# A rotation layer with the QR row product first and its matrices in both partition halves, and weights split by ScalarE and VectorE

## The diff under test

In the QR loop the row product is issued before the dot products, as soon as the first third of the columns is updated, and VectorE's chain loses the product of sign and norm and the row copy. The exponential's matrices lie in both partition halves, four batches in each, so that every elementwise operation covers 128 partitions and half the columns, and the products of the two halves alternate. A conditioning piece is no longer one of twelve: the four quarters go to four column strips in three steps for each layer, at steps 15, 24 and 33. The rounds of the inverse overlap squaring and multiplication. The application of the rotation is unrolled and pipelined over four pairs of batches, reads x without a copy, and the first layer norm is placed inside it. GpSimd keeps only the first attention split; ScalarE rounds and VectorE subtracts the others, six MLP pieces in the attention stage of each layer and three attention pieces in the MLP passes before layers two and three.

```diff
-ADA_AT = (13, 28, 50)
-assert SQUARES + SQUARINGS <= D and ADA_AT[-1] + 14 <= D
+ADA_AT = (15, 24, 33)
+ADA_OUT, ADA_TAILS, ADA_T = 3, 7, 8
+X_AT = (58, 59)
+HB = B // 2
...
-            def split_mlp(w, slot):
...
-            pool.wait_ge(s["e_mod"], 4 * LAYERS)
-            pool.wait_ge(s["l_aup"], 16 * (D - 1))
-            split_mlp(1, 0)
-            for l in range(1, LAYERS):
-                pool.wait_ge(s["t_v"], l * B * LT)
-                split_attention(l)
-                pool.wait_ge(s["m_f2"], l * CHUNKS * CT)
-                split_mlp(2 * l + 1, 0)
-
...
+            for p in range(HB):
+                for k in range(KT):
+                    if p == 0:
+                        continue
+                    if k == 1:
+                        act.wait_ge(s["z_zr"], p)
+                        act.activation(l0_zr, ps[:, L0_Z, T:2 * T], ACT.Copy).then_inc(s["z_zro"], 1)
+                    x_out(p, k)
+                act.wait_ge(s["z_z"], p + 1)
+                act.activation(l0_z, ps[:, L0_Z, 0:T], ACT.Copy).then_inc(s["z_zo"], 1)
+            act.wait_ge(s["z_zr"], HB)
+            act.activation(l0_zr, ps[:, L0_Z, T:2 * T], ACT.Copy).then_inc(s["z_zro"], 1)
...
+                def rounded_weights(w, j):
+
+                    piece = sets_before[w] + j
+                    act.wait_ge(s[f"l_stage{piece % 2}"], staged_count(piece))
+                    for x, hi, _, _, _ in piece_views(w, j):
+                        last = act.activation(hi, x, ACT.Copy)
+                    last.then_inc(s["v_hi"], 1)
+
...
 
                     more, inside = b + 1 < B, b >= 0
+                    if 0 <= b < MLP_PIECES:
+                        if b == 0:
+                            act.wait_ge(s["e_mod"], LAYERS)
+                            act.wait_ge(s["m_f2"], FIRST[l] * CT)
+                        rounded_weights(2 * l + 1, b)
...
+                    dve.wait_ge(s["e_mod"], l + 1)
                 piece = slice(q * ADA_PIECE, (q + 1) * ADA_PIECE)
-                V.tensor_tensor(mods_sb[:, piece], ps[0:B, 2, 0:ADA_PIECE], ab_sb[:, piece], ALU.add).then_inc(s["e_modo"], 1)
+                V.tensor_tensor(mods_sb[:, piece], ps[q * HP:q * HP + B, 2, 0:ADA_PIECE], ab_sb[:, piece], ALU.add
+                                ).then_inc(s["e_modo"], 1)
...
                 link(V.tensor_scalar(sgnh, piv, 0.0, -0.5, ALU.is_ge, ALU.add))
                 V.tensor_tensor(half_piv, sgnh, piv, ALU.mult)
+                V.tensor_scalar(isg, ident[0:KC, jj], sgnh, None, ALU.mult)
                 if j + 1 < D:
-                    V.tensor_copy(row_q[:, rest], ps[0:KC, 7, rest])
+                    V.tensor_scalar(rs_q[:, rest], ps[0:KC, 7, rest], sgnh, None, ALU.mult)
                 dve.wait_ge(s["q_sq"], j + 1)
                 start_link(V.reciprocal(ry, y0))
                 V.tensor_scalar(sng, norm2, 1e-36, None, ALU.max)
                 end_link()
                 link(V.scalar_tensor_tensor(nb2, norm2, ry, y0, ALU.mult, ALU.add))
-                V.scalar_tensor_tensor(dd_q[:, jj], half_piv, nb2, sng, ALU.mult, ALU.add)
-                link(V.tensor_tensor(nb, sgnh, nb2, ALU.mult))
-                if j == D - 1:
-                    V.scalar_tensor_tensor(v_top[:, jj], ident[0:KC, jj], nb, v_top[:, jj], ALU.mult, ALU.add).then_inc(s["q_at"], 1)
+                if j + 1 == D:
+                    V.scalar_tensor_tensor(dd_q[:, jj], half_piv, nb2, sng, ALU.mult, ALU.add).then_inc(s["q_dd"], 1)
+                    V.scalar_tensor_tensor(v_top[:, jj], isg, nb2, v_top[:, jj], ALU.mult, ALU.add).then_inc(s["q_v"], 1)
                     return
+                start_link(V.scalar_tensor_tensor(dd_q[:, jj], half_piv, nb2, sng, ALU.mult, ALU.add))
+                V.scalar_tensor_tensor(w_q[:, rest], rs_q[:, rest], nb2, ps[0:KC, 6, rest], ALU.mult, ALU.add)
+                end_link()
                 V.reciprocal(rdd, dd_q[:, jj])
-                V.scalar_tensor_tensor(w_q[:, rest], row_q[:, rest], nb, ps[0:KC, 6, rest], ALU.mult, ALU.add)
-                link(V.scalar_tensor_tensor(v_top[:, jj], ident[0:KC, jj], nb, v_top[:, jj], ALU.mult, ALU.add))
+                link(V.scalar_tensor_tensor(v_top[:, jj], isg, nb2, v_top[:, jj], ALU.mult, ALU.add))
                 link(V.tensor_scalar(ws_q[:, rest], w_q[:, rest], rdd, -1.0, ALU.mult, ALU.mult))
-                for k in range(KT):
-                    ins = V.scalar_tensor_tensor(a_q[:, k, rest], ws_q[:, rest], v_q(k)[:, jj], a_q[:, k, rest], ALU.mult, ALU.add)
-                    if k == 0:
-                        start_link(ins)
-                end_link()
+
+                def reflect(k):
+                    return V.scalar_tensor_tensor(a_q[:, k, rest], ws_q[:, rest], v_q(k)[:, jj], a_q[:, k, rest], ALU.mult, ALU.add)
+
                 nxt = slice(j + 1, j + 2)
-                V.tensor_tensor(v_top[:, nxt], a_q[:, 0, nxt], below[:, nxt], ALU.mult).then_inc(s["q_at"], 1)
+                reflect(0).then_inc(s["q_a0"], 1)
+                reflect(1)
+                dve.wait_ge(s["q_a0"], j + 1)
+                V.tensor_tensor(v_top[:, nxt], a_q[:, 0, nxt], below[:, nxt], ALU.mult).then_inc(s["q_m"], 1)
+                reflect(2).then_inc(s["q_at"], 1)
...
                     dve.wait_ge(s["x_sqo"], i + 1)
-                    link(V.tensor_scalar(emask[:], cur2, EXP_NORM, None, ALU.is_gt))
-                    mask = emask[:].unsqueeze(2).broadcast_to((D, B, D))
+                    link(V.tensor_scalar(emask[:], cur2, EXP_NORM * 2.0 ** i, None, ALU.is_gt))
+                    mask = emask[:].unsqueeze(2).broadcast_to((P, HB, D))
+
+                    def blocks(x):
+                        return x.rearrange("p (b d) -> p b d", b=HB)
+
                     dve.wait_ge(s["x_sq"], i * 2 + 2)
-                    halved = V.tensor_scalar(cur2, cur2, 0.5, None, ALU.mult)
-                    V.copy_predicated(ex.rearrange("p (b d) -> p b d", b=B), mask, ps[0:D, 3, :].rearrange("p (b d) -> p b d", b=B))
-                    V.copy_predicated(ex_t.rearrange("p (b d) -> p b d", b=B), mask,
-                                      ps[0:D, 4, :].rearrange("p (b d) -> p b d", b=B)).then_inc(s["x_sqo"], 1)
-                    link(halved)
+                    V.copy_predicated(blocks(ex), mask, blocks(ps[:, 3, 0:HB * D]))
+                    V.copy_predicated(blocks(ex_t), mask, blocks(ps[:, 4, 0:HB * D])).then_inc(s["x_sqo"], 1)
+                if j == SQUARES + SQUARINGS:
+                    dve.wait_ge(s["x_sqo"], SQUARINGS + 1)
+                    V.tensor_tensor(ex, ex, ident8, ALU.subtract).then_inc(s["x_ex"], 1)
...
+            def rotated(p):
+
+                for lt in range(LT):
+                    for u in range(2):
+                        dve.wait_ge(s["z_d"], (p * LT + lt) * 2 + u + 1)
+                        xt = x_sb[:, (p + u * HB) * LT + lt, :]
+                        V.tensor_tensor(xt, ps[:, L0_D[lt * 2 + u], 0:C], xt, ALU.add).then_inc(s["z_x"], 1)
 
...
                 if l == 0:
-                    layer_norm(0, CT, units_a[l])
+                    for p in range(HB):
+                        rotated(p)
+                        if p == CB - 1:
+                            dve.wait_ge(s["z_x"], 2 * LT * CB)
+                            layer_norm(0, CT, units_a[l])
+                    dve.wait_ge(s["z_x"], LT * B)
                     rests_of_h(units_a[l], 0, 0)
 
...
+                def rest_of_weights(w, j):
+
+                    dve.wait_ge(s["v_hi"], split_count(w, j))
+                    for _, _, x, hi, low in piece_views(w, j):
+                        last = V.tensor_tensor(low, x, hi, ALU.subtract)
+                    last.then_inc(s["v_done"], 1)
 
...
 
                     more, norm = b + 1 < B, b + 3 < B + CB
+                    if 0 < b <= MLP_PIECES:
+                        rest_of_weights(2 * l + 1, b - 1)
                     if more:
...
         def _(pe):
             def qr_step(j):
 
-                pe.wait_ge(s["q_at"], j + 1)
+                if j:
+                    pe.wait_ge(s["q_a0"], j)
+                else:
+                    pe.wait_ge(s["q_m"], 1)
+                pe.matmul(ps[0:KC, 7, j:D], ident[0:KC, j:j + 1].broadcast_to((KC, KC)), a_q[:, 0, j:D], start=True, stop=True
+                          ).then_inc(s["q_r"], 1)
+                pe.wait_ge(s["q_m"], j + 1)
                 for k in range(KT):
+                    if j and k == 1:
+                        pe.wait_ge(s["q_at"], j)
                     last = pe.matmul(ps[0:KC, 6, j:D], v_q(k)[:, j:j + 1].broadcast_to((KC, KC)), a_q[:, k, j:D],
                                      start=(k == 0), stop=(k == KT - 1))
                 last.then_inc(s["q_d"], 1)
-                pe.matmul(ps[0:KC, 7, j:D], ident[0:KC, j:j + 1].broadcast_to((KC, KC)), a_q[:, 0, j:D], start=True, stop=True
-                          ).then_inc(s["q_r"], 1)
 
             def batches(bank, lhs, rhs):
 
```

(179 more changed lines are left out.)

245 lines of the change are left out of this document (109 added, 136 removed).

## The computation

```python
def layer0(x, cond, P, W, b):                    # D = 64, N = 288
    U, _ = qr(P)                                 # 288 x 64
    v = silu(cond) @ W.T + b                     # 8 x 2016
    A = upper(v) - upper(v).T                    # 8 skew matrices 64 x 64
    R = expm(A)
    z = einsum('btn,nd->btd', x, U)
    return x + einsum('btd,nd->btn', einsum('btd,bde->bte', z, R) - z, U)

def layer(x, c):                                 # three times, other weights
    sh_a, sc_a, g_a, sh_m, sc_m, g_m = split(silu(c) @ W_ada + b_ada, 6)
    x = x + g_a * attention(layer_norm(x) * (1 + sc_a) + sh_a)
    h = layer_norm(x) * (1 + sc_m) + sh_m
    return x + g_m * (gelu(h @ w1 + b1) @ w2 + b2)   # the last: top 2 of 4 experts
```

## The kernel as it stood

| what | value |
| --- | --- |
| time before, median of 3 runs | 2042.95 us (2040.91 to 2044.17) |
| the profiled execution's own time | 2040.32 us |
| its span | 2038.6 us |
| busy over the span: TensorE, VectorE, ScalarE, GpSimd | 90%, 59%, 38%, 5% |
| 200 to 318 us: TensorE busy, VectorE busy, granted clock | 110.87 us, 71.25 us, 1.00 |
| 318 to 342 us: the same | 15.44 us, 13.80 us, 1.00 |
| 358 to 420 us: the same | 43.01 us, 28.17 us, 0.84 |
| 420 to 470 us: the same | 41.05 us, 28.00 us, 0.76 |
| value products of attention, 128x32 weights, 256 columns | 1536 instructions, 112.2 us |
| 128x512 activation of ScalarE, 128x512 subtraction of VectorE | 594 ns, 692 ns |

### Profiler output for the unedited kernel

How to read it: one execution, slowest core, us unless ns; L and a number is a source line. 1 busy time by engine, 2 the same in 40 slices (tenths; PEclk the granted TensorE clock), 3 DMA queues, 4 the chain that set the end, 5 groups by cost and what they waited for, 6 DMA issues and landing times. The chain is left out here.

```text
span 2038.6 us, 32967 instructions
## 1 busy us (share of the span) xinstructions
PE 1833.8 (90%) x13281; PEld 1480.5 (73%) x13281; DVE 1212.1 (59%) x3424; ACT 774.5 (38%) x1347; POOL 101.5 (5%) x98
## 2 busy tenths in 40 slices
PE   7788996779999799699998996899988999999998
PEld 4355873467777598567776886677767999999997
DVE  5675655447677465667765666567755454564434
ACT  2000000235545354254554442454544344553432
POOL 0300001200000100400001004000000000000000
PEclk9999999969999799799997997799998999999999
DMA  5110101100000000100001011000001112221100
GB/s 136 32 42 1 42 1 34 31 1 5 7 4 7 28 25 30 41 3 5 7 4 31 25 30 41 1 7 5 7 4 59 51 53 62 62 85 45 50 18 24
DMA packets 36119, 58.45 MB, mean 29 GB/s; under 512 B 4517, under 2 KB 30448, under 8 KB 35970
## 3 DMA queue, kind: packets, MB, share of 16 engines
q1 hardware_dynamic: 35970, 56.38, 9.9%
HBM read 53.78 MB, written 2.53 MB: 28 GB/s over the span
## 5 line engine op out<-in xcount | busy, mean ns | idle before, releaser
L1094 DVE TENSOR_TENSOR mid_l<-mid,mid_h 128x512 fp32r<-128x512 f32 x216 | 148.7, 692 | 274.1 <-ACT mid L697 273.3
L1031 DVE TENSOR_REDUCE nmax<-ps 128x4 f32<-128x1024 f32 x192 | 235.0, 1224 | 101.7 <-PE ps L1491 100.9
L696 ACT ACTIVATE mid_h<-ps 128x512 fp32r<-128x512 f32 x216 | 129.6, 600 | 393.4 <-PE ps L1396 393.4
L1644 PE MATMUL ps<-w_h,mid_h 128*128 128x288 f32 x864 | 258.4, 299 | 12.3 <-DVE mid_l L1094 9.8
L628 ACT ACTIVATE p_t<-ps 128x1024 f32<-128x1024 f32 x192 | 196.9, 1026 | 171.3 <-PE ps L1517 171.1
L1644 PE MATMUL ps<-w_h,mid_l 128*128 128x288 f32 x864 | 257.9, 299 | 0.0
L1644 PE MATMUL ps<-w_l,mid_h 128*128 128x288 f32 x864 | 257.6, 298 | 0.0
L1644 PEld LDWEIGHTS ps<-w_h,mid_h 128*128 128x128 f32 x864 | 165.2, 191 | 23.6 <-DVE mid_l L1094 14.5
L1644 PEld LDWEIGHTS ps<-w_l,mid_h 128*128 128x128 f32 x864 | 165.2, 191 | 8.8
L1644 PEld LDWEIGHTS ps<-w_h,mid_l 128*128 128x128 f32 x864 | 164.8, 191 | 0.0
L1517 PE MATMUL ps<-q_r,k_r 32*128 32x256 f32 x768 | 131.8, 339 | 24.9 <-ACT p_t L628 22.6
(11 more groups left out here) (285 smaller groups left out, 3666.8 us busy)
## 6 DMA issues: line engine op xcount, KB each, us to landing
stage<-in_L_cond_w_dram SPq DMA_DIRECT2D x36, 576.0 KB
stage<-in_L_cond_w_dram SPq DMA_DIRECT2D x36, 144.0 KB
gate_a<-mods_scratch SPq DMA_DIRECT2D x24, 144.0 KB, 3.1
gate<-mods_scratch SPq DMA_DIRECT2D x24, 144.0 KB, 3.6
x_sb<-in_x_dram SPq DMA_DIRECT2D x1, 2304.0 KB, 24.2
stage<-in_L_cond_W_fc_dram SPq DMA_DIRECT2D x4, 576.0 KB
out_dram<-x_sb SPq DMA_DIRECT2D x4, 576.0 KB, 4.2
w_nat<-in_L_cond_W_dram SPq DMA_DIRECT2D x4, 567.0 KB
```

The source lines that it names most:

```text
L696: act.activation(mid_h[:, m % RING, :], ps[:, 2 + m % 2, :], ACT.Gelu_apprx_tanh)
L1031: V.tensor_reduce(nmax[:, :, 2 * p:2 * p + 2, ONE].rearrange("p l i -> p i l"), ps[:, MAXIMA:MAXIMA + 2, :].rearrange("p i (l t) -> p i l ...
L1094: V.tensor_tensor(mid_l[:, m % RING, :], mid32[:, m % RING, :], mid_h[:, m % RING, :], ALU.subtract).then_inc(s["m_lo"], 1)
L1644: last = pe.matmul(ps[:, 4 + i, 0:C], x[:, m % RING, cols], y[slot][:, m, :], start=(m == 0 and j == 0), stop=(m == FT - 1 and j == 2))
```

## Timing with the edit

New time over old: 0.925, so faster.

The kernel takes 1888.17 us (1887.03 to 1892.31), 0.925 of the 2041.93 us that the kernel before took beside it, 95% interval 0.923 to 0.927. About 154 us went away, where 88 were forecast; the forecast's range began at 1925 us.

The account below looks back on a forecast made before the run. Up to 342 us the kernel was taken as bound by a serial loop of 64 QR steps. Sum: 2043 - 80 (loop) - 20 (loop's end to attention) + 12 (weight pieces) = 1955 us, 8 times in 10 between 1925 and 1987.

Parts of the forecast that it names:

- GpSimd's weight splits: Eighteen weight pieces, costing the path nothing on GpSimd, move into attention on ScalarE and VectorE: 12 us lost.
- The added work in attention: In attention, each moved piece costs an estimated 1.4 us on both ScalarE and VectorE, half of it exposed.
- The loop: The serial loop of 64 QR steps, which also carries the matrix exponential, saves 80 us.
- Up to the Taylor series: In the loop's earlier part, before the series steps: 14 us saved.
- the series: In the loop, series steps fall from 5.3 us each to about 3.7: 20 us saved.
- the squarings: In the loop, two banks take about 2.4 us, squaring steps fall from 5.63 to near 4.0; 17 steps save 28.
- conditioning and the rest: In the squaring steps, conditioning no longer stretches them, which saves some 18 us.
- The bare step: A loop step bound by neither squaring nor conditioning falls from 3.87 us to an estimated 3.35.
- the link dropped from VectorE: In the bare step, dropping a VectorE link, together with sending the row first, gives an estimated 3.35 us.
- products in both partition halves overlap: In the exponential, matrices in both halves put two products into separate array quarters; two banks in about 2.4 us, from 4.0.
- From the loop's end to the first attention product: In this 72 us stretch, pipelining and the overlapped normalisation should save 20 us.
- TensorE's clock, the chief worry on the slow side: Slow case: halves don't overlap, loop clock falls to half level, attention loses 25: 2060 us; chance of slower 0.04.

## Looking back

### Why the prediction was wrong

**Direction right, size much too small: 88 us forecast, 154 measured, 1888 us under a range that began at 1925. The step that failed worst is the one on GpSimd's weight splits.** The prediction said that on GpSimd they cost the path nothing and that moved to ScalarE and VectorE they would cost 12 us. It gave no row for the nothing; the page before shows GpSimd 5% busy, which doesn't say who waits for it. Measured, the move alone saves 33.5 us (2006.96 against 2040.42 us), and added to the new rotation 45.6 (1888.17 against 1933.73).

**Most of the 154 us is the shorter rotation: 90 us in the loop and 30 behind it; with the rotation restructured and the splits left on GpSimd the kernel took 1933.73 us, 107 less than before.** The splits are the part that was forecast with the wrong sign.

**The cause of their gain is that GpSimd's roundings and subtractions had held up VectorE's operations that work from SBUF alone.** At the head of layer two, where its attention begins, four products of 128x288 took 8.05 us beside GpSimd and 1.55 without, four sums 5.86 and 1.56; subtractions with an operand in PSUM took the same either way, and TensorE, behind them, stood still for 10.9 us there and 13.3 at the head of layer three. With only the start of GpSimd's work put behind these operations, and the same work done, 17 us were saved; the collision moved in part to the layer norm. This was readable in the kernel before: a mean of 2070 ns for an operation that takes 450 elsewhere, and a TensorE wait of 13.3 us for VectorE, just while GpSimd is at its split. The 4 us that the MLP passes lost as well no run takes apart. A page of the Trainium skill, GPSIMD Engine Reference (Specifications), says that GpSimd shares its SBUF interface with VectorE and contends with VectorE's instructions that have two SBUF inputs or use a two-port mode, and the Trainium skill's page Trainium Architecture — The Big Picture (What this means for kernel authors) calls it an exclusive lock and not a split of bandwidth. The trace agrees: with the new rotation beside GpSimd's split, an operation on one column took 2.29 us during a GpSimd subtraction of 2.62, where it took 0.22 a step later.

**The added work in attention cost nearly nothing.** Six pieces raised VectorE's busy time in the first attention stage by 6.4 us and ScalarE's by 5.6; the stage took 284.9 us against 284.7 before, and 283.5 with the new rotation and GpSimd's splits, so 1.4 us more than there. Half of 1.4 us for each piece, 4 us a stage, had been forecast. Neither engine was the bottleneck: VectorE was busy for 187 of 285 us, TensorE for 258. The attention pieces that moved into the MLP passes were not in the sum; those passes got 4 us shorter all the same.

**The loop: 80 us forecast, 90 saved.** The reasons held in kind. Up to the Taylor series 14 us were forecast and 14.4 saved, in the series 20 and 18.3, in the squarings 46 and 48.7. That the squarings came so near is in part luck, for two errors offset: a bank of eight 64x64 products came to 0.91 to 1.07 us where 1.2 was put and a squaring step to 3.36 where 4.0 was put, so that 17 steps saved 39 us and not 28, while conditioning and the rest had stretched these steps by only 12 us in all, and 18 had been put down to be saved. The last eight steps were left out of the sum and gave 8.6 us, since conditioning products and their waits ended there as well. The bare step, one without squaring or conditioning, was forecast at 3.35 us and is 3.31, down from 3.87; with the row product alone put back behind the dot products it is 3.80 us and the kernel 20 us slower, so the order is nearly all of it, and the link dropped from VectorE, which the forecast counted beside it, hardly any. What else of the 90 us each single part of the rebuilt loop gave, no run takes apart.

**That products in both partition halves overlap was right.** A bank's 16 records of 64x64 products took 57 ns each when the halves alternate and 115 ns in one half. With four products of each half in turn two banks of eight took 2.51 us, against 1.98 alternating and 4.00 before; where one half ran alone in that order, its records started as far apart as before, 0.10 to 0.11 us, so the shorter rows are not the reason. The Trainium skill's page TensorEngine Tiling (Array Packing), under Key Properties, says that different tiles of the array can load weights and multiply in parallel; the trace agrees with that. The same page of the Trainium skill, under Restrictions and Gotchas, says that different row tiles cannot access one PSUM bank at the same time; here both halves write into one bank, in different partitions, and the rate doubles all the same, so the measurement and the page differ.

**From the loop's end to the first attention product: 20 us forecast, 30.5 saved.** The right term, undersized. Inverse and U took 16.9 us and take 10.5; the application, from U to its last product, took 42.2 and takes 24.4 (4.8 us for a pair and no longer 9.1 to 13.3); the layer norm behind it, now inside the pipeline, leaves 6.4 us of 12.7. GpSimd's part here is small: without its splits, and with the old rotation, this stretch is 2.3 us shorter. Which of its changes gave how much no run shows.

**Sum of the misses, by the profiled executions:** 43 us in the layers, 10 in the loop, 10 behind it. TensorE's clock, the chief worry on the slow side, stayed at its full 2.4 GHz in the loop (granted 1.00 from 0 to 264 us), though TensorE was busy for only 24 of 40 us between 65 and 105; behind the loop, from 264 to 300 us, it was 0.81.

### What to carry to other kernels

An engine with 5% of busy time need not be free: here 81 us of GpSimd's work less saved 33.5 us. Before you write down that its work is free, look at what the other engines' same operations take while it runs and while it doesn't. Where a chain crosses three engines, send first the product whose consumer has something to do while the others are under way; here sending the row product first gave 0.49 us in a step of 3.8. When one part of a change shortens a serial stretch, check which other work slides into it: the faster rotation alone lost 13 us to GpSimd work that had lain behind the loop.

### What the runs showed of the hardware that was not expected

- The operations of VectorE with two inputs in SBUF that began well inside a GpSimd subtraction ended with it or just behind it, whatever their size: beside subtractions of 2.6 us they took 2.29 us for 96x1 and 2.48 for 128x2. A rounding by GpSimd held them too: 1.16 us for 96x1 beside one of 1.14. An operation on one SBUF tensor and two scalars was held as well (2.67 us for 96x20). Subtractions that read one operand from PSUM were not held: 0.68 us for 128x512 beside a GpSimd subtraction of 2.71.
- Four conditioning products with eight columns of weights each, in four column strips, took 1.63 us together, as one did before (1.61).
- TensorE overlaps products of different quarters across groups and banks, without alternation in the program: the last four records of one bank, two products, ran beside the first four of the next.
